# Routed block results written to rows of their own and summed at the end, with the shared expert's instructions interleaved

## The chip, the cores and the metric

The kernel runs on one core of a Trainium2 chip. The metric is the device time of one execution in microseconds (us). The engines of the core are named as the profile names them: PE (TensorE, matmuls), PEld (its weight loads), DVE (VectorE), ACT (ScalarE), POOL (GpSimd) and SP (SyncE, which here only issues DMAs). Engines run their own instruction streams and meet at semaphores.

## The reference, cut to what matters

The input x has 4 sequences of 512 tokens with 256 features, T = 2048 tokens. First comes an attention layer with 16 heads over a context; its output is added to x. Then comes the layer that the change touches, a mixture of experts on the normalised tokens xf:

```python
scores = softmax(xf @ gate_w.T); _, idx = top_k(scores + gate_b, 2)       # 8 experts, 2 choices a token
rw[t, idx] = scores[t, idx]                                                  # weight of each choice
expert(x) = silu((x @ w1 + b1) * (x @ w3 + b3)) @ w2 + b2                    # 256 -> 352 -> 256
out = x + sum_e rw[t, e] * expert_e(xf[t]) + shared_expert(xf[t])
```

All is float32. Each token takes part in two of the eight routed experts and in the one shared expert.

## The kernel before, in words

Constants of the code: B = 4 sequences, TB = 4 tiles of P = 128 tokens in a sequence, NT = 16 tiles, KC = 2 slices of the 256 features, F = 352 hidden features in FC = 3 chunks (128, 128, 96), E = 8 experts, TOP_K = 2.

**Attention** takes the first 304 us of the span and is not touched. Its last steps leave xres (x plus the attention output, in SBUF) and xn (its normalised rows, each followed by four extra columns: two for the weights, one for the first choice's expert code, one for the token's number). The order of all work is written out by hand, engine by engine, and nothing reorders it.

**The shared stage** runs next. On PE it is `sh_up(b, c)`, the two first products of chunk c for sequence b (512 tokens), into a pair of PSUM banks that alternates with the number 3b + c; and `sh_down(b)`, the product with sw2 into banks 6 and 7. Between them ACT does `sh_first` (bias on the first product), DVE `sh_product` (second product plus bias, times the first) and ACT `sh_silu`; DVE's `sh_add(b, half)` adds the result of sh_down to xres and increments s_y1. `sh_up` number n waits for product n-2, and `sh_down(b)` for the three silus of its sequence. The buffer sh_z has two parts, so product n also waits for silu n-2.

Mixed into this stage is the routing. The logits of sequences 0 to 2 are there at its start. `choose` finds the two experts, `weights` their weights, and `counts` (PE) with `take_counts` and `slots` (DVE) give each token and choice a slot row in DRAM, sorted by expert. The last sequence follows later: PE adds its output projection, DVE normalises it (`norm_rstd`, `norm_apply`), PE does `router_transpose` and `router_product`, and DVE a second `choose`, `weights` and `slots`. POOL scatters every tile twice into `slot_rows` by indirect DMA (L601): 24 scatters after the first `slots`, 8 more after the second. `block_table` then cuts the sorted rows into 39 blocks of 128 rows of one expert each. Meanwhile SP loads all expert weights (L459 to L466), writes padding rows behind each expert's rows (L473), and copies xres to the DRAM tensor `sums` (`sums_start`, L484), sequence by sequence as the shared result is added.

**The block loop** does one block in each step. SP loads 128 slot rows (L480), PE transposes them (L1497), multiplies by w1 and w3 of the block's expert (L1506), transposes the hidden values (L1515) and multiplies by w2 (L1523); DVE and ACT work between (L1194 to L1200, L730 to L743). DVE's `side` reads the extra columns of the rows: it finds out whether the row is its token's first or second choice, sets the weight `wslot` and the row number `token`. `results` (L1217) multiplies the block's result by `wslot` into e_o, which has two buffers. POOL then adds e_o to the rows `token` of `sums` by an indirect DMA with accumulation (L610). As two blocks may hold the same token, each of these waits until the one before has landed (s_add), and `results(n)` waits for the addition of block n-2.

**The end**: SP waits for both s_add semaphores and copies `sums` to the output with one DMA inside DRAM of 2 MB (L511).

## Time and profile before

| | us |
|---|---|
| median of 3 runs | 593.49 |
| lowest and highest | 589.96, 594.56 |
| profiled execution, its own time | 588.84 |
| its span in the profile | 587.1 |

| engine | busy us | share of the span |
|---|---|---|
| PE | 511.5 | 87% |
| PEld | 264.9 | 45% |
| DVE | 389.8 | 66% |
| ACT | 228.4 | 39% |
| POOL | 143.3 | 24% |

Times in rows count from the start of the span. The span is the part that the profile covers; the execution's own time has 1.74 us more around it. Busy time is no bound by itself: what counts is which wait ends last in each stage. The shared stage lies between about 304 and 392 us, the block loop between 394 and 578 us, and the output copy behind it.

### The profile page before, as it was taken

Reading aid. Unit: us, or ns where it says so; the run is one execution under the profiler, and the core shown is the slowest. Engines: PE = TensorE matmul, PEld = TensorE weight load, DVE = VectorE, ACT = ScalarE, POOL = GpSimd, SP = SyncE. Lnnn points to the kernel's source line nnn. Section 1 sums busy time; section 2 is a strip of 40 time slices with the busy share of each in tenths; the row PEclk is TensorE's granted clock in tenths of the full one; section 3 lists DMA queues with packets and bytes.
Section 4 is the critical chain, followed back from the end, with each engine's and each line's share of the span. In section 5 each row is a group of like instructions: output and inputs, shape, how many; then the busy total and the mean of one; then the engine's idle time right before and its main releaser. Section 6 shows DMA issues by size and latency. Waiting matters only on the chain.

```text
span 587.1 us, 9491 instructions
## 1 busy us (share of the span) xinstructions
PE 511.5 (87%) x2297; PEld 264.9 (45%) x2298; DVE 389.8 (66%) x965; ACT 228.4 (39%) x477; POOL 143.3 (24%) x134
## 2 busy tenths in 40 slices
PE   4689479999999999999895988979999999999950
PEld 2344112222332332233452744646777776666730
DVE  5888899999889979986459453125555545554530
ACT  2333105777566756657522232022323233232310
POOL 1134550011000001010002773002333333333331
PEclk9989858999999999999999699899999999999975
DMA  7569700432222423200049945112333433343325
GB/s 247 160 212 266 244 30 4 106 82 65 65 64 65 96 61 92 66 2 2 1 130 393 374 174 171 37 43 46 59 60 54 65 61 54 58 65 57 54 29 160
DMA packets 46524, 59.81 MB, mean 102 GB/s; under 512 B 7065, under 2 KB 41858, under 8 KB 46466
## 3 DMA queue, kind: packets, MB, share of 16 engines
q1 hardware_dynamic: 39346, 50.12, 29.1%
q0 software_dynamic: 7152, 9.38, 9.6%
q8 instruction: 12, 0.20, 0.1%
q14 instruction: 14, 0.11, 0.1%
HBM read 39.46 MB, written 21.99 MB: 105 GB/s over the span
## 4 chain that ended last, share of the span: by engine, by line
PE 50%; DMA 20%; DVE 17%; issue 6%; ACT 3%; SPq 1%; DVEq 1%; POOLq 0%; POOL 0%; ACTq 0%
DMA sums<-work,token 17%; PE ps L1338 9%; PE ps L1391 8%; PE ps L1441 6%; PE ps L1506 6%; DVE nmax L876 5%; PE ps L1314 5%; PE ps L1452 4%; PE ps L1523 3%; DVE work L1217 2%; ACT arena L670 2%; PE ps L1327 2%; DMA xres<-in_x 2%; PE ps L1364 2%; PE ps L1271 1%
## 5 line engine op out<-in xcount | busy, mean ns | idle before, releaser
L670 ACT ACTIVATE arena<-ps 128x512 f32<-128x512 f32 x256 | 135.4, 601 | 100.2 <-PE ps L1391 99.1
L876 DVE TENSOR_REDUCE nmax<-ps 128x1 f32<-128x512 f32 x256 | 161.3, 671 | 14.4 <-PE ps L1314 14.0
L1314 PE MATMUL ps<-arena 112*128 112x512 bf16 x256 | 101.4, 403 | 9.7 <-DVE nmax L876 8.6
L1506 PE MATMUL ps<-arena,work 128*128 x312 | 105.5, 461 | 0.7 <-ACT work L730 0.7
L1391 PE MATMUL ps<-arena 114*128 114x512 bf16 x256 | 96.4, 386 | 3.9 <-ACT arena L670 2.8
L610 POOL DMA_INDIRECT sums<-work,token x39 | 60.7, 1558 | 156.1 <-DVE work L1217 123.7
L1338 PE MATMUL ps<-arena 128*32 128x512 f32 x512 | 68.2, 604 | 1.0 <-DVE tA L898 1.0
L1506 PEld LDWEIGHTS ps<-arena,work 128*128 128x128 f32 x312 | 54.7, 190 | 22.0 <-issue 3.6
L1391 PEld LDWEIGHTS ps<-arena 114*128 114x128 bf16 x256 | 24.7, 98 | 81.1 <-ACT arena L670 49.0
L1523 PE MATMUL ps<-arena,work 128*128 (+1 forms) x234 | 57.7, 382 | 0.7 <-ACT work L743 0.7
L736 ACT ACTIVATE work<-work 128x352 f32<-128x352 f32 x39 | 19.4, 496 | 85.7 <-DVE work L1200 85.7
L1523 PEld LDWEIGHTS ps<-arena,work 128*128 128x128 f32 (+1 forms) x234 | 44.7, 191 | 13.1 <-issue 1.0
L567 POOL COPY arena<-arena 128x256 f32<-128x256 f32 x16 | 11.1, 696 | 147.1 <-PE ps L1338 147.1
L1314 PEld LDWEIGHTS ps<-arena 112*128 112x128 bf16 x256 | 25.2, 99 | 42.8 <-DVE nmax L876 25.7
L1441 PE MATMUL ps<-work,sw_sb 128*128 128x512 f32 (+1 forms) x96 | 42.3, 595 | 0.0
L1217 DVE TENSOR_SCALAR work<-ps,wslot 128x256 f32<-128x256 f32 x39 | 18.9, 484 | 35.1 <-DMA sums<-work,token 34.0
L1194 DVE TENSOR_TENSOR work<-ps,arena 128x352 f32<-128x352 f32 x39 | 20.5, 525 | 31.4 <-issue 18.6
L601 POOL DMA_INDIRECT slot_rows<-xn,slot x32 | 31.0, 968 | 25.7 <-DVE slot L1096 16.3
L1452 PE MATMUL ps<-sw_sb,work 128*128 128x256 f32 (+1 forms) x96 | 26.5, 441 | 6.7 <-ACT work L705 4.4
L1196 DVE TENSOR_TENSOR work<-ps,arena 128x352 f32<-128x352 f32 x39 | 20.2, 518 | 15.4 <-PE ps L1506 15.4
L697 ACT ACTIVATE work<-ps,sb_sb 128x512 f32<-128x512 f32 (+1 forms) x12 | 8.2, 686 | 56.2 <-PE ps L1441 56.2
L741 ACT ACTIVATE work<-ps 128x256 f32<-128x256 f32 x39 | 14.9, 383 | 35.0 <-PE ps L1515 35.0
(156 smaller groups left out, 539.0 us busy)
## 6 DMA issues: line engine op xcount, KB each, us to landing
arena<-q_parts SPq DMA_DIRECT2D x32, 192.0 KB, 3.7
arena<-k_parts SPq DMA_DIRECT2D x32, 192.0 KB, 4.0
arena<-in_L_ffn_w SPq DMA_DIRECT2D x16, 352.0 KB
work<-slot_rows SPq DMA_DIRECT2D x39, 130.0 KB, 2.1
arena<-in_L_ffn_b SPq DMA_DIRECT2D x2, 1408.0 KB
xres<-in_x SPq DMA_DIRECT2D x4, 512.0 KB, 7.6
work<-in_ctx SPq DMA_DIRECT2D x4, 512.0 KB, 7.0
arena<-in_L_ffn_w SPq DMA_DIRECT2D x8, 256.0 KB
```

Source lines behind the costliest of these rows:

```text
L601: pool.indirect_dma_start(out=xs_dram, out_offset=bass.IndirectOffsetOnAxis(ap=slot[:, k, j:j + 1], axis=0), in_=xn[:, j, :], in_offset=No ...
L610: pool.indirect_dma_start(out=acc_dram, out_offset=bass.IndirectOffsetOnAxis(ap=token[:, n % 4:n % 4 + 1], axis=0), in_=e_o[:, n % 2, :], ...
L670: act.activation(probs[:, GH * (t % 2) + j, :], ps[:, BS2 + S2_BANK[n], :], ACT.Exp).then_inc(s_exp, 1)
L876: dve.tensor_reduce(nmax[:, par, u:u + 1], ps[:, BR + bank, :], AX_X, ALU.max, negate=True).then_inc(s_rc, 1)
L1217: dve.tensor_scalar(e_o[:, par, :], ps[:, 6 + par, 0:D], wslot[:, q:q + 1], None, ALU.mult).then_inc(s_oe, 1)
L1314: pe.matmul(ps[:, BR + bank, :], q_st[0:SR, slot_, j, P * c:P * c + P], k_st[0:SR, slot_, j, :], start=True, stop=True).then_inc(s_rp, 1)
L1338: ins = pe.matmul(ps[32 * j:32 * j + 32, BPV, :], v_grp[:, g % 2, t, j, :], probs[:, 4 * (t % 2) + j, :], start=(t == 0), stop=(t == TB - 1))
L1391: pe.matmul(ps[:, BS2 + S2_BANK[n], :], k_st[0:SR + 2, g, j, P * t:P * t + P], q_st[0:SR + 2, g, j, :], start=True, stop=True).then_inc(s_ ...
L1441: ins = pe.matmul(ps[0:rows, 2 * (n % 2) + half, :], sw13_sb[:, k, F * half + P * c:F * half + P * c + rows], x2T[:, b, k, :], start=(k == ...
L1452: ins = pe.matmul(ps[:, 6 + j // 2, D * (j % 2):D * (j % 2) + D], sh_hT[0:rows, c, P * j:P * j + P], sw2_sb[0:rows, c, :], start=(c == 0), ...
L1506: ins = pe.matmul(ps[:, 1 + 2 * par + half, 0:F], xbT[:, par, k, :], w13_sb[:, ex, k, F * half:F * half + F], start=(k == 0), stop=(k == K ...
L1523: ins = pe.matmul(ps[:, 6 + par, 0:D], e_hT[0:rows, par, c, :], w2_sb[0:rows, ex, c, :], start=(c == 0), stop=(c == FC - 1))
```

## The change: what it does

Two things are changed. **Results**: `sums` is replaced by a DRAM tensor `results` with one row for each token and choice (4096 rows) and rows for padding. The token's number in a slot row is now a float with NT p + j for the token in partition p of tile j, and T is added for a second choice (the scatter's rows carry it with T added, and `side` subtracts T where the row is a first choice). POOL's indirect DMA per block has no accumulation and no wait for the one before; `results(n)` waits for the write of block n-2. The copies of xres to `sums` are gone. The padding rows get their number from a second, 4-byte-wide DMA, at the start for the spare blocks and again behind each expert's rows. At the end SP gathers the two choices' rows into SBUF with 8 DMAs of 512 KB, DVE adds each sequence's two parts to xres (two instructions a sequence, in the order of the gathers), and SP writes each sequence to the output.

**Order**: on PE, ACT and DVE the instructions of the shared stage are put in another order; their number and shapes stay. On PE it is now: sh_up(0,0), output projection, counts, sh_up(0,1), (0,2), (1,0), sh_down(0), router_transpose, sh_up(1,1), router_product, sh_up(1,2), (2,0), counts, sh_down(1), sh_up(2,1), (2,2), (3,0), sh_down(2), sh_up(3,1), (3,2), x_transpose(0), sh_down(3), x_transpose(1), and then the first block's products.

```diff
-    out_v = out.rearrange("b s d -> (b s) d").rearrange("(p r) d -> p (r d)", p=P)
+    out_v = out.rearrange("b (j p) d -> b p j d", p=P)
 
 
     q_dram = nc.dram_tensor("q_parts", (B, 3 * NG, DK, GH * S), BF16).ap()
     k_dram = nc.dram_tensor("k_parts", (B, 3 * NG, DK, GH * S), BF16).ap()
     xs_dram = nc.dram_tensor("slot_rows", (SPARE + SPARE_BLOCKS * P, XW), F32).ap()
-    acc_dram = nc.dram_tensor("sums", (T + P, D), F32).ap()
+    res_dram = nc.dram_tensor("results", (TOP_K * T + (E + SPARE_BLOCKS) * P, D), F32).ap()
...
+        gath = arena[:, 0:TOP_K * NT * D].rearrange("p (k j d) -> p k j d", k=TOP_K, j=NT)
...
-            sp.dma_start(xs_dram[SPARE:SPARE + SPARE_BLOCKS * P, :].rearrange("(n p) d -> p n d", p=P),
-                         zrow[:, :].rearrange("p (a d) -> p a d", a=1).to_broadcast([P, SPARE_BLOCKS, XW])).then_inc(s_zero, 16)
-            sp.dma_start(acc_dram[T:T + P, :], zrow[:, 0:D]).then_inc(s_init, 16)
+            spare = xs_dram[SPARE:SPARE + SPARE_BLOCKS * P, :].rearrange("(n p) d -> p n d", p=P)
+            sp.dma_start(spare[:, :, 0:XW - 1], zrow[:, :].rearrange("p (a d) -> p a d", a=1).to_broadcast(
+                [P, SPARE_BLOCKS, XW - 1])).then_inc(s_zero, 16)
+            sp.dma_start(spare[:, :, XW - 1:XW], pad_row[:, E:E + SPARE_BLOCKS].rearrange("p (n a) -> p n a", a=1)).then_inc(s_zero, 16)
...
-                sp.dma_start(xs_dram[bass.ds(behind, P), :], zrow[:, :]).then_inc(s_zero, 16)
+                sp.dma_start(xs_dram[bass.ds(behind, P), 0:XW - 1], zrow[:, :]).then_inc(s_zero, 16)
+                sp.dma_start(xs_dram[bass.ds(behind, P), XW - 1:XW], pad_row[:, e:e + 1]).then_inc(s_zero, 16)
...
-            def sums_start(b):
-                sp.wait_ge(s_y1, 1 + 2 * b + 2)
-                sp.dma_start(acc_dram[S * b:S * b + S, :].rearrange("(j p) d -> p j d", p=P),
-                             xres[:, TB * b:TB * b + TB, :]).then_inc(s_init, 16)
-
 
             AHEAD = 4
             sp.wait_ge(s_blk, 1)
             first_of = [first_slot(n) for n in range(2)]
-            sums_start(0)
-            sp.wait_ge(s_zero, 16 + 16 * E)
+            sp.wait_ge(s_zero, 32 + 32 * E)
             sp.wait_ge(s_scat, 16 * TOP_K * NT)
             for n in range(2):
                 rows_in(n, n, first_of[n])
-            for b in range(1, B):
-                sums_start(b)
             for n in range(2, AHEAD):
                 rows_in(n, n % 2, first_slot(n))
...
-            sp.wait_ge(s_add[0], 16 * ((MAX_BLOCKS + 1) // 2))
-            sp.wait_ge(s_add[1], 16 * (MAX_BLOCKS // 2))
-            sp.dma_start(out_v, acc_dram[0:T, :].rearrange("(p r) d -> p (r d)", p=P)).then_inc(s_out, 16)
-            sp.wait_ge(s_out, 16)
+            sp.wait_ge(s_res[0], 16 * ((MAX_BLOCKS + 1) // 2))
+            sp.wait_ge(s_res[1], 16 * (MAX_BLOCKS // 2))
+            for b in range(B):
+                for k in range(TOP_K):
+                    sp.dma_start(gath[:, k, TB * b:TB * b + TB, :],
+                                 res_dram[T * k:T * k + T, :].rearrange("(p j) d -> p j d", p=P)[:, TB * b:TB * b + TB, :]
+                                 ).then_inc(s_g[b], 16)
+            for b in range(B):
+                sp.wait_ge(s_fin, b + 1)
+                sp.dma_start(out_v[b], xres[:, TB * b:TB * b + TB, :]).then_inc(s_out, 16)
+            sp.wait_ge(s_out, 16 * B)
...
-            pool.iota(xn_i[:, :, D + 3], [[P, NT]], base=0, channel_multiplier=1).then_inc(s_const, 1)
-            pool.wait_ge(s_const, 11)
-            pool.iota(zrow[:, :].bitcast(I32)[:, D + 3:XW], [[1, 1]], base=T, channel_multiplier=1).then_inc(s_const, 1)
+            pool.iota(xn[:, :, D + 3], [[1, NT]], base=T, channel_multiplier=NT,
+                      allow_small_or_imprecise_dtypes=True).then_inc(s_const, 1)
+            pool.iota(pad_row[:, :], [[P, E + SPARE_BLOCKS]], base=TOP_K * T, channel_multiplier=1,
+                      allow_small_or_imprecise_dtypes=True).then_inc(s_const, 1)
...
-            pool.wait_ge(s_init, 16 * (B + 1))
             for n in range(MAX_BLOCKS):
                 pool.wait_ge(s_oe, n + 3)
-                if n:
-                    pool.wait_ge(s_add[1 - n % 2], 16 * ((n + 1) // 2))
                 pool.indirect_dma_start(
-                    out=acc_dram, out_offset=bass.IndirectOffsetOnAxis(ap=token[:, n % 4:n % 4 + 1], axis=0),
-                    in_=e_o[:, n % 2, :], in_offset=None, compute_op=ALU.add).then_inc(s_add[n % 2], 16)
+                    out=res_dram, out_offset=bass.IndirectOffsetOnAxis(ap=token[:, n % 4:n % 4 + 1], axis=0),
+                    in_=e_o[:, n % 2, :], in_offset=None).then_inc(s_res[n % 2], 16)
...
             sh_first(0, 2)
             sh_silu(0, 1)
+            sh_silu(0, 2)
+            sh_first(1, 0)
             x2T_evac(B - 1, 4)
-            sh_silu(0, 2)
+            sh_first(1, 1)
+            sh_silu(1, 0)
             exp_logits(1, NT - TB, NT)
-            for b in range(1, B):
+            sh_first(1, 2)
+            sh_silu(1, 1)
+            sh_silu(1, 2)
+            for b in range(2, B):
...
             norm_var(last + 2 * TB)
+            sh_product(0, 1)
+            norm_rstd(last + 2 * TB, 2 + B)
+            norm_apply(last + N_LN, 0, NT - TB)
+            sh_product(0, 2)
             take_counts(0, 0, NT - TB)
             slots(0, NT - TB)
-            norm_rstd(last + 2 * TB, 2 + B)
-            norm_apply(last + N_LN, 0, NT - TB)
-            sh_product(0, 1)
-            sh_product(0, 2)
+            sh_product(1, 0)
+            sh_add(0, 0)
+            sh_add(0, 1)
+            sh_product(1, 1)
             logits(B - 1, B, 4)
             dve.wait_ge(s_gl, 2)
             shift_logits(NT - TB, NT)
             choose(1, NT - TB, NT)
+            sh_product(1, 2)
             weights(NT - TB, NT)
-            sh_add(0, 0)
-            sh_add(0, 1)
-            sh_product(1, 0)
             take_counts(1, NT - TB, NT)
             slots(NT - TB, NT)
             dve.tensor_copy(fill[:, :], cum[:, NT, :]).then_inc(s_fill, 1)
-            sh_product(1, 1)
-            sh_product(1, 2)
+            sh_product(2, 0)
             block_table()
-            sh_add(1, 0)
-            sh_add(1, 1)
-            for b in range(2, B):
-                for ch in range(FC):
-                    sh_product(b, ch)
+            for b in range(1, B):
                 for half in range(2):
                     sh_add(b, half)
+                if b + 1 < B:
+                    for ch in range(1, FC):
+                        sh_product(b + 1, ch)
+                if b + 2 < B:
+                    sh_product(b + 2, 0)
...
-                dve.tensor_copy(token[:, q:q + 1], row[:, D + 3:XW].bitcast(I32))
                 dve.wait_ge(s_first, n + 1)
+                dve.tensor_scalar(token[:, q:q + 1], first[:, q:q + 1], -float(T), row[:, D + 3:XW], ALU.mult, ALU.add)
...
-                    dve.wait_ge(s_add[par], 16 * r)
+                    dve.wait_ge(s_res[par], 16 * r)
...
+            for b in range(B):
+                js = slice(TB * b, TB * b + TB)
+                dve.wait_ge(s_g[b], 16 * TOP_K)
+                dve.tensor_tensor(xres[:, js, :], xres[:, js, :], gath[:, 0, js, :], ALU.add).then_inc(s_sum, 1)
+                dve.wait_ge(s_sum, b + 1)
+                dve.tensor_tensor(xres[:, js, :], xres[:, js, :], gath[:, 1, js, :], ALU.add).then_inc(s_fin, 1)
...
+            sh_up(1, 0)
+            pe.wait_ge(s_cntc, 1)
+            sh_down(0)
             pe.wait_ge(s_lastx, 2)
             router_transpose(B - 1, 4)
+            sh_up(1, 1)
             router_product(B - 1, 4)
-            pe.wait_ge(s_cntc, 1)
-            sh_down(0)
-            sh_up(1, 0)
+            sh_up(1, 2)
+            sh_up(2, 0)
             counts(1, NT - TB, NT)
-            sh_up(1, 1)
-            sh_up(1, 2)
             pe.wait_ge(s_cntc, 2)
             sh_down(1)
-            for b in range(SB, B):
-                for c in range(FC):
+            for b in range(2, B):
+                for c in range(1, FC):
                     sh_up(b, c)
-                sh_down(b)
+                if b + 1 < B:
+                    sh_up(b + 1, 0)
+                    sh_down(b)
 
             pe.wait_ge(s_ew, 16 * (3 * E + 4))
             pe.wait_ge(s_blk, 1)
             pe.wait_ge(s_gl, 2)
-            pe.wait_ge(s_z1, FC * B)
+            pe.wait_ge(s_z1, FC * B - 1)
...
+            sh_down(B - 1)
             x_transpose(1, 1, 0)
             ex_first = expert_of(0)
+            pe.wait_ge(s_z1, FC * B)
```

## Rows read from the trace of the kernel before

**Rows 1.** The page, part 4: shares of the chain that ended last.

```profile
DMA sums<-work,token 17%; PE ps L1338 9%; PE ps L1391 8%; PE ps L1441 6%; PE ps L1506 6%; DVE nmax L876 5%; PE ps L1314 5%; PE ps L1452 4%; PE ps L1523 3%; DVE work L1217 2%; ACT arena L670 2%; PE ps L1327 2%; DMA xres<-in_x 2%; PE ps L1364 2%; PE ps L1271 1%
```

**Rows 2.** Chain of waits in the shared stage: start us, us, what.

```profile
309.50 6.93 PE ps L1441 x16
316.43 5.79 issue
322.22 1.96 PE ps L1355 x8
...
324.85 3.58 PE ps L1364 x16
328.43 8.29 PE ps L1452 x24
...
367.37 7.14 PE ps L1452 x24
...
387.03 5.46 PE ps L1452 x24
```

**Rows 3.** Busy time by stretch: us, engines' busy us, PE clock, DMA share, GB/s.

```profile
309.00:316.40 7.40, 7.15 (x18) 2.82 (x18) 6.78 (x28) 2.60 (x3) 0.00 (x0) 1.00 1.07 393
322.00:328.40 6.40, 5.49 (x25) 5.12 (x25) 1.44 (x3) 3.52 (x5) 4.88 (x6) 0.50 1.08 341
399.60:433.40 33.80, 33.80 (x154) 24.93 (x153) 18.51 (x55) 10.51 (x33) 10.98 (x7) 1.00 0.34 54
578.00:581.00 3.00, 0.00 (x0) 0.00 (x0) 0.00 (x0) 0.00 (x0) 0.00 (x0) 0.50 0.97 350
```

**Rows 4.** Chain of waits in the block loop: the first products, and eight steps between two rows.

```profile
394.39 2.64 PE ps L1506 x8
399.65 1.19 PE ps L1506 x4
...
433.46 1.19 PE ps L1506 x4
```

**Rows 5.** Timeline of POOL: start us, us, instruction, idle before and releaser.

```profile
358.39 0.96 POOL L601 DMA_INDIRECT slot_rows<-xn,slot  x1 [0.30 <-issue]
403.43 1.61 POOL L610 DMA_INDIRECT sums<-work,token  x1 [44.08 <-DVE work L1217]
...
574.59 1.56 POOL L610 DMA_INDIRECT sums<-work,token  x1 [2.87 <-DMA sums<-work,token]
```

**Rows 6.** Timeline of SP: padding writes, the first row loads, the output copy.

```profile
345.18 8.32 SPq L473 DMA_DIRECT2D slot_rows<-zrow  x8
...
361.02 0.89 SPq L480 DMA_DIRECT2D work<-slot_rows  x2
...
578.11 0.62 SPq L511 DMA_DIRECT2D out_x<-sums  x1
```

**Rows 7.** Timeline of DVE, from the first slots to the block table.

```profile
314.20 0.35 DVE L1083 COPY cnt<-ps 128x192 f32<-128x192 f32 x1
...
318.44 0.18 DVE L1096 CAST slot<-slotf 128x24 int32<-128x24 f32 x1
...
322.05 1.39 DVE L1019 SCALAR_TENSOR_TENSOR work<-ps,sb_sb,work 128x512 f32<-128x512 f32 x2
328.47 0.19 DVE L1009 COPY lg<-ps 128x32 f32<-128x32 f32 x1 [5.03 <-PE ps L1364]
...
333.96 0.69 DVE L1027 TENSOR_TENSOR xres<-ps,xres 128x512 f32<-128x512 f32 x1
...
348.58 0.15 DVE L1100 TENSOR_TENSOR total<-cum 128x8 f32<-128x8 f32 x1
...
354.14 1.44 DVE L1027 TENSOR_TENSOR xres<-ps,xres 128x512 f32<-128x512 f32 x2
```

**Rows 8.** DMA issues: size in KB and median us from issue to landing.

```profile
work<-slot_rows SPq DMA_DIRECT2D x39, 130.0 KB, 2.1
...
sums<-xres SPq DMA_DIRECT2D x4, 512.0 KB, 3.1
```

More of the change, by code:

```diff
@@ L70, in xattn_moe_kernel @@
         xn = sb("xn", [P, NT, XW])
-        xn_i = xn[:, :, :].bitcast(I32)
         wq_sb = sb("wq_sb", [P, KC, D])
@@ L193, in xattn_moe_kernel @@
         token = sb("token", [P, 4], I32)
-        zrow = sb("zrow", [P, XW])
+        zrow = sb("zrow", [P, XW - 1])
+        pad_row = sb("pad_row", [P, E + SPARE_BLOCKS])
         ps = stack.enter_context(nc.psum_tensor("ps", [P, 8, 512], F32))
@@ L282, in xattn_moe_kernel @@
         s_first = sem("s_first")
-        s_init = sem("s_init")
-        s_add = [sem(f"s_add{r}") for r in range(2)]
+        s_res = [sem(f"s_res{r}") for r in range(2)]
+        s_g = [sem(f"s_g{b}") for b in range(B)]
+        s_sum = sem("s_sum")
+        s_fin = sem("s_fin")
         s_out = sem("s_out")
```

## The prediction

> **What bounds the kernel now.** I read three views. The chain that ended last gives its largest share, 17%, to the accumulating DMAs into `sums` [rows 1]. That share is no gain yet: the question is what would hold the loop without them. The chain in order of time answers it. Early in the block loop the chain is all PE, with eight steps from 399.65 to 433.46, so 4.226 us a step [rows 4], and in that stretch PE is busy for all of its 33.8 us at a granted clock of 1.00, the level of 2.4 GHz [rows 3]. POOL's additions go from 403.43 to 574.59 in 38 intervals [rows 5], so 4.504 us each. So the additions are slower than PE by 0.28 us a block: PE runs ahead until the two buffers are full and then goes at their pace. Third, the stage before: from 309.50 to the first block product at 394.39 [rows 2, 4] PE has only some 63 us of work in 85 us. The reader should see two kinds of loss: idle time (5.79 us before router_transpose, 2.2 before each later sh_down), and work that took longer at a lower clock (sh_down took 8.29 and 7.14, but 5.46 at its fastest) [rows 2]. The 8.29 begins in a stretch whose granted clock was 0.50, the level of 1.2 GHz [rows 3], right behind the idle of 5.79 us.
>
> **Part 1, the shared stage.** PE's instructions are the same in number. At the full clock: eleven sh_up (the first lies before 309.50) at 3.465 (6.93 for two) = 38.1; four sh_down at 5.46 = 21.8; router_transpose and router_product, halved from 1.96 and 3.58 since they ran at 0.50, = 2.8; counts and transposes 0.4 [rows 2]. Sum 63.1. What is left to find is the waits, by following the new order with the rows' durations:
>
> sh_up(1,0) starts at 316.43, where PE sat idle before. It needs product (0,1), which DVE now does right after norm_var, by 315.0. It ends at 319.9. sh_down(0) needs silu (0,2): DVE does product (0,1) 0.7, rstd and norm_apply 3.6 (318.44 to 322.05, less the cast) [rows 7], then product (0,2) 0.7, ended near 319.4, and silu ends at 320.0. Wait 0.2. It ends at 325.5; router_transpose 326.5 (xn was ready at 318.6); sh_up(1,1) 330.0, which hides ACT's copy of x2T; router_product 331.9; sh_up(1,2) 335.3; sh_up(2,0) 338.8. Under the last two DVE does logits, choose and weights, 5.5 us (328.47 to 333.96 [rows 7]) and one product, and take_counts follows the second counts: wait 0.3. sh_down(1) from 339.2 to 344.7; its silus are done by 338.6, ACT's table switch included. sh_up(2,1), (2,2), (3,0) to 355.1: product (2,1) comes behind slots (to 341.6), product (2,0) and block_table (5.6) and two adds (1.4) [rows 7], at 350.2, and is wanted at 351.6. sh_down(2) to 360.5, sh_up(3,1), (3,2) to 367.4. Only the last sh_down still has the old wait: from its last sh_up through ACT, DVE and ACT, 2.2 us as before 367.37 and 387.03. In it x_transpose(0) and its ACT copy are hidden. Waits in all: 0.2 + 0.3 + 2.2 = 2.7. So the first block product starts at 309.5 + 63.1 + 2.7 = 375.3 in place of 394.39: **-19.1**.
>
> The cover for that: the rows of block 0 have to be there. DVE does the first `slots` (4.3 us from 314.20 [rows 7]) behind 0.7 + 3.6 + 0.7 = 5.0 us of moved work, so POOL's 32 scatters, a queue without other waits, end 5.0 later: the last starts at 363.4, lands 2.63 later (358.39 to 361.02 [rows 5, 6]) at 366.1, and the rows load in 2.1 [rows 8], so at 368.2. PE asks at 367.4; the 0.8 falls into the 2.2 wait. On SP the padding is 16 DMAs in place of 8 (8.32 us for eight [rows 6]); even at the old price each it is 16.6 from 342, and 2.1 to land, 361: hidden by the scatters. Twin DMAs of 4 bytes have no row. I take nothing for them; the bound is the 2.1 of a row load, eight times in series, 17 us behind 361, of which some 11 would show. Between nothing and 11, nothing is nearer: the 130 KB beside each twin lands in the same 2.1 in which latency is most. The removed copies of xres (L484) were waiting for the shared adds and cost PE nothing.
>
> **Part 2, the loop.** Before: from 394.39 to the landing of the last addition at 578.11, 183.7. Now: 9.04 to POOL's first DMA (403.43), 38 steps at 4.226 = 160.6, less 1.2 since the last block has no next products between its own, and 2.63 for a plain indirect write to land, as the last scatter. Sum 171.1: **-12.6**. The write of block n-2 has 8.45 us to land before e_o is wanted. POOL takes 0.96 a write [rows 5] where it took 1.56, within 4.2. DVE's `token` now follows `first`, 0.1 us in a stretch where DVE is busy 18.5 of 33.8 us [rows 3]; the next add had 0.6 us to spare. SP's four early row loads lose the copies between them; the loads of blocks 2 and 3 still follow `side`, as before.
>
> **Part 3, the end.** Before: 578.11 to 587.1, 9.0. Now 4.19 MB of gathers. Reads of weights into SBUF went at 393 GB/s [rows 3], so 10.7, and a DMA of 512 KB alone landed in 3.1 [rows 8], 1.33 of it stream, so 1.8 of latency: 12.5. Then the last sequence's two adds: from 0.69 for 512 columns [rows 7], 1.2 to 1.4 for 1024, so 2.6; the three others keep pace with their gathers (2.67 each). The output DMA has the shape of the old copy to `sums`, 3.1 [rows 8], and 0.8 closes the span as before. Sum 19.0: **+10.0**. Bounds: at the 350 GB/s of the old output copy [rows 3] +1.3 more; if the early outputs push the last gathers back, 2.7 more. The Trainium skill (DMA: Bandwidth & Descriptors, Specifications) puts the HBM limit of a core at about 358 GB/s, which would make the gathers 11.7, 1.0 us more than I take; the trace's 393 in a stretch of HBM reads is above it, so the row decides.
>
> **Sum.** -19.1 - 12.6 + 10.0 = -21.7: span 565.4, and the profiled execution 588.84 becomes 567.1. That execution was 0.8% under the median of 593.49; from the median it is 571.8. The median is what will be measured, and the faster execution stands for some spread below it: I say 571.
>
> **Rivals.**
> - *The rows come late.* The scatters or paddings become what the loop waits for. For it: the margin is 1.4 us, the scatters start 5.0 later, and there are 1,024 more small writes beside them. Against: the DMA share was 1.07 and 1.08 while the weights loaded [rows 3], and the scatters kept their pace through that. Between 3 us (scatters) and the bound of 11 for the twins: 574 to 582. Chance 12%, one in four of it the twins. The Trainium skill (same page, same section) says that below 512 B the DMA engines read, modify and write; the twins are that case, and no row here shows its price.
> - *The loop keeps the pace of 4.50.* The indirect write would hold it without accumulation. Then 10.5 comes back: 582. For it: the pace is POOL's interval and no row shows a plain write in the loop. Against: the scatters follow each other every 1.25 us with no wait for a landing (the last of 32 starts 39.9 after the slots are cast [rows 5, 7]). Chance 7%.
> - *The lower clock stays.* The idle of 2.2 before the last sh_down remains, and behind one such idle sh_down took 7.14, 1.7 too many [rows 2]; other stretches of the 63 us could fall as well. Price 1.7 to 7: 573 to 578. Chance 10%.
> - *The end is dear and the kernel is slower.* The gathers would not stream but land one behind the other like the row loads, 130 KB in 2.1 us [rows 8], 62 GB/s: 67 us instead of 12.5, so 626. The gains are eaten where the gathers take 34 us, and it is slower by over 1% from 40 us, or 105 GB/s, down. Against: 512 KB landed in 3.1, so most of the 2.1 is latency, and all eight are issued without a wait. Chance 3%.
> - *Nothing changes*, as the new order is stalled elsewhere by the same 19 us and the end takes its worst: 588 to 598. For it, every queue is in order and one late product stops three engines; against, the closest margin I found is 1.4. Chance 4%, 3 of it within 1%.
>
> My forecast, 565 to 576, has 64%. The range of 563 to 583 takes in the late rows, the slow loop and the clock, and leaves out the last two and what may be better than 563. A measurement of this kernel tells about 1% from no change: faster by more 0.93, within 0.03, slower 0.04.
>
> **What would show it.** In the profile after: no idle above 1 us on PE between 309 and 367, and a clock of 1.00 there; the first L1506 product near 375; the loop at 4.23 a step with PE busy throughout; POOL's DMA_INDIRECT at about 1.0 us and never waiting for a landing; 13 us from the last write to the last gather, 19 to the end. It would be wrong if x_transpose(0) or the first steps wait for a DMA, if POOL's writes land later than two steps, or if the span ends more than 22 us behind the last write.

## The result, and the profile after

The changed kernel takes 568.32 us, the median of 4 runs (567.23 to 569.83), against 592.24 (589.96 to 594.56) for the kernel before: ratio 0.9598, 95% interval 0.9548 to 0.9648. The forecast was 571 in a range of 563 to 583. The profiled execution took 567.44 with a span of 565.7; the forecast's sum had 567.1 and 565.4.

The page's part 4 (shares of the chain that ended last) has lost the DMAs into `sums` that led it [rows 1]. The two products of the block loop lead now, and the gathers stand at 2%. The page follows this chain back only to about 379 us, a third of the span, so its shares are not to be held against those of before one by one:

```profile
PE ps L1526 16%; PE ps L1543 9%; PE ps L1535 2%; DMA arena<-results 2%; PE ps L1517 1%; SPq L510 1%; DMA results<-work,token 0%; DVE xres L1253 0%; DVE xres L1255 0%; POOL results L612 0%; DVE work L1210 0%; ACT work L744 0%; DVE work L1227 0%; POOLq L61 0%
```

**The shared stage.** PE's timeline from the first counts to the first block product (start us, us, instruction, idle before it and releaser), to be held against [rows 2]:

```profile
310.28 0.20 PE L1447 MATMUL ps<-selb,tri 128*128 128x96 bf16 x1 [1.30 <-DVE selb L1077]
...
310.37 10.53 PE L1458 MATMUL ps<-work,sw_sb 128*128 128x512 f32 x24
320.87 5.43 PE L1469 MATMUL ps<-sw_sb,work 128*128 128x256 f32 x24
...
330.45 1.85 PE L1381 MATMUL ps<-gw_sb,work 128*128 128x8 f32 x16
...
339.67 5.46 PE L1469 MATMUL ps<-sw_sb,work 128*128 128x256 f32 x24 [0.39 <-DVE cnt L1091]
344.96 10.46 PE L1458 MATMUL ps<-work,sw_sb 128*128 128x512 f32 x24
355.26 5.36 PE L1469 MATMUL ps<-sw_sb,work 128*128 128x256 f32 x24
360.46 7.03 PE L1458 MATMUL ps<-work,sw_sb 128*128 128x512 f32 x16
369.64 0.41 PE L1517 MATMUL ps<-ident,work 128*128 128x128 f32 x2 [2.15 <-DMA work<-slot_rows]
369.90 5.43 PE L1469 MATMUL ps<-sw_sb,work 128*128 128x256 f32 x24
...
375.39 3.71 PE L1526 MATMUL ps<-arena,work 128*128 x12
```

The reader should see one idle time of 0.39 and one of 2.15 between 310 and 375, and every sh_down at 5.4, where before two of the four took 7.14 and 8.29. From the counts product to the first block product it is 65.1 us in place of 85.1 (309.3 to 394.4). The stretches confirm the clock (us, busy us of PE, PEld, DVE, ACT and POOL, PE clock, DMA share, GB/s), beside the 0.50 of [rows 3]:

```profile
320.90:339.20 18.30, 18.30 (x74) 11.55 (x74) 10.82 (x45) 7.61 (x11) 11.11 (x12) 1.00 1.05 350
384.00:418.00 34.00, 34.00 (x154) 25.04 (x153) 19.95 (x58) 10.62 (x33) 7.67 (x8) 1.00 0.22 63
552.40:555.40 3.00, 0.00 (x0) 0.00 (x0) 2.58 (x3) 0.00 (x0) 0.00 (x0) 0.50 1.02 414
```

**The loop.** POOL's indirect DMAs (busy ns min/median/max, first and last start, and their time to landing), to be held against [rows 5]:

```profile
L612 POOL DMA_INDIRECT results<-work,token x39: 958/958/961, 384.4 to 544.0; - x39
DMA to landing us min/median/max: 2.4/2.9/3.2
```

They go with PE now: in the second stretch above PE is busy for all of its 34.0 us at a clock of 1.00. In the chain the same place of a step stands at 385.31 and, eight steps on, at 419.18: 4.234 a step.

**The end.** The timelines of SP and DVE:

```profile
546.40 3.89 SPq L510 DMA_DIRECT2D arena<-results  x8
554.03 8.68 SPq L515 DMA_DIRECT2D out_x<-xres  x4
...
551.52 1.22 DVE L1253 TENSOR_TENSOR xres<-xres,arena 128x1024 f32<-128x1024 f32 x1 [7.82 <-DMA arena<-results]
...
559.82 1.23 DVE L1253 TENSOR_TENSOR xres<-xres,arena 128x1024 f32<-128x1024 f32 x1 [0.47 <-DMA arena<-results]
561.08 1.22 DVE L1255 TENSOR_TENSOR xres<-xres,arena 128x1024 f32<-128x1024 f32 x1
```

The last gather is there at 559.8, 13.4 us after the last write has landed at 546.40; two adds take 2.5, and the last output and the close 3.4. That is 19.3 in place of 9.0.

### The profile page after: what moved, and what is told of

Read it like the earlier page. It is cut to its first block and busy times, and to the rows that moved or that the text cites. A ratio compares the mean times of both kernels' runs of the same rounds, so it can differ in the third digit from the quotient of the medians.

```text
span 565.7 us, 9491 instructions
## 1 busy us (share of the span) xinstructions
PE 502.6 (89%) x2297; PEld 261.0 (46%) x2298; DVE 405.3 (72%) x973; ACT 228.4 (40%) x477; POOL 120.3 (21%) x134
## 5 line engine op out<-in xcount | busy, mean ns | idle before, releaser
L612 POOL DMA_INDIRECT results<-work,token x39 | 37.4, 959 | 142.0 <-DVE work L1227 142.0
L1543 PEld LDWEIGHTS ps<-arena,work 128*128 128x128 f32 (+1 forms) x234 | 44.5, 190 | 13.1 <-issue 1.0
L1458 PEld LDWEIGHTS ps<-work,sw_sb 128*128 128x128 f32 (+1 forms) x96 | 17.0, 181 | 21.9 <-issue 21.8
```

The source lines that it names most:

```text
L612: pool.indirect_dma_start(out=res_dram, out_offset=bass.IndirectOffsetOnAxis(ap=token[:, n % 4:n % 4 + 1], axis=0), in_=e_o[:, n % 2, :], ...
L1458: ins = pe.matmul(ps[0:rows, 2 * (n % 2) + half, :], sw13_sb[:, k, F * half + P * c:F * half + P * c + rows], x2T[:, b, k, :], start=(k == ...
L1543: ins = pe.matmul(ps[:, 6 + par, 0:D], e_hT[0:rows, par, c, :], w2_sb[0:rows, ex, c, :], start=(c == 0), stop=(c == FC - 1))
```

## The experiments

To compare kernels whose executions differ, I cut every profile at four points: the counts product, the first block product, the start of POOL's last indirect DMA in the loop, and the end of the span. All figures are us of the profiled execution; "pace" is the mean of the 38 intervals between POOL's DMAs, and "landing" their median time from issue.

| kernel | counts at | shared stage | loop | end | span | pace | landing |
|---|---|---|---|---|---|---|---|
| before | 309.3 | 85.1 | 180.2 | 12.5 | 587.1 | 4.51 | 3.8 |
| before_look_a | 308.9 | 86.3 | 182.2 | 13.1 | 590.5 | 4.56 | 3.8 |
| before_look_b | 311.6 | 85.9 | 181.0 | 12.5 | 591.0 | 4.53 | 3.8 |
| after | 310.3 | 65.1 | 168.6 | 21.7 | 565.7 | 4.20 | 2.9 |
| after_again | 308.9 | 66.6 | 168.6 | 21.7 | 565.8 | 4.20 | 3.0 |
| order_only | 314.6 | 65.0 | 182.6 | 12.7 | 574.9 | 4.54 | 3.8 |
| results_only | 312.5 | 85.9 | 168.2 | 22.0 | 588.6 | 4.20 | 2.9 |
| plain_chained | 312.8 | 66.8 | 168.6 | 21.8 | 570.0 | 4.20 | 3.0 |
| accumulate_unchained | 311.8 | 65.0 | 172.5 | 23.3 | 572.6 | 4.29 | 3.8 |
| up_after_down | 311.2 | 71.1 | 168.5 | 21.6 | 572.4 | 4.20 | 3.0 |
| split_last_down | 311.3 | 64.4 | 168.5 | 21.8 | 566.0 | 4.20 | 3.0 |
| add_per_gather | 311.7 | 66.4 | 168.5 | 21.7 | 568.3 | 4.20 | 3.0 |
| bf16_results | 311.1 | 65.0 | 168.5 | 18.8 | 563.4 | 4.20 | 2.8 |
| best | 308.6 | 64.4 | 168.5 | 20.6 | 562.1 | 4.20 | 2.8 |

The first column varies by 6 us between executions of kernels whose code up to there does the same attention work. The ratio of whole times is thus no guide for a difference of 2 us; the columns behind the first are.

**after_again** is the changed kernel once more. Expected were a ratio of 0.955 to 0.965 and a span of 565 to 566; it came to 0.959 (0.9545 to 0.9635) and 565.8.

**order_only** is the kernel before with the four hunks of the change that reorder ACT, DVE and PE, and nothing else.

> The kernel before with the new order of the shared stage alone; results are still accumulated into sums and copied out. My theory, that the parts add: the first block product moves from 394.4 to about 375.3 us, the loop keeps its pace of 4.50 us (183.7 us from the first product to the landing of the last addition) and the end its 9.0 us, so the span is near 568 us, 19 less than before, ratio 0.968. Rival, that the two parts need each other (the loop's early row loads are queued on SP behind the copies of xres, which wait for the last shared add): the loop starts late or loses time in its first steps, and the gain is 12 us or less.

Ratio 0.9631 (0.9574 to 0.9689), median 573.74. The shared stage is 65.0, the loop 182.6 and the end 12.7: the stage is that of the changed kernel, the loop is 0.4 above the longest of the three looks at the kernel before, and the end is among theirs. The first theory holds, the interaction does not show. The span is 574.9, not 568: the attention ended 5.3 us later in this execution (314.6), and the loop took 2.4 more than in the first look at the kernel before, against 1.0 less in the stage.

**results_only** is the change without those four hunks.

> The kernel before with the new way of the results alone, in the old order of the shared stage. My theory: the first block product stays at 394.4, the loop takes 171.0 us to the landing of the last write and the end 19.3, so the span is near 584.7, 2.4 less than before, ratio 0.996. Rival, that the results part carries most of the whole gain of 21.4 us: span 570 or less. Second rival, that without the new order it is a loss: the end costs 10.3 more and the loop gives back less than that, ratio 1.00 to 1.01.

Ratio 0.9888 (0.984 to 0.9937), median 589.24. The stages are as the first theory has them (85.9, 168.2, 22.0), and both rivals fall, but the gain is larger than 0.996: the interval excludes it. A good part of it lies not in this kernel but in the base: counted from the counts product its profile has 276.1 us, 1.7 to 5.5 under the three looks at the kernel before (277.8, 281.6, 279.4), where the medians are 5.9 apart. What is left is not explained. The table's stages add up: the shared stage gives about -20, the loop -12 to -14, the end +9. Counted in the same way order_only has 260.3 and the kernel before 279.6 in the mean, so the two parts together would leave 256.8, and after and after_again have 255.4 and 256.9. By the ratios alone the parts would give 0.952 for the measured 0.9598, a gap that is no larger than the three intervals allow.

**plain_chained** and **accumulate_unchained** take apart what held the old loop: the wait for the landing, or the accumulation.

```diff
 # plain_chained: POOL, in the block loop
                 pool.wait_ge(s_oe, n + 3)
+                if n:
+                    pool.wait_ge(s_res[1 - n % 2], 16 * ((n + 1) // 2))
 # accumulate_unchained: POOL; results filled with zeros by one DMA before the expert weights
+            pool.wait_ge(s_init, 16)
-                    in_=e_o[:, n % 2, :], in_offset=None).then_inc(s_res[n % 2], 16)
+                    in_=e_o[:, n % 2, :], in_offset=None, compute_op=ALU.add).then_inc(s_res[n % 2], 16)
```

> The changed kernel, but POOL again waits for the landing of each indirect write before it issues the next; the writes stay plain. If the landing of an accumulating DMA (3.7 us and some 0.7 to get going again) sets the old pace of 4.50, a chain of plain writes takes 2.4 to 2.9 + 0.7 = 3.1 to 3.6 a block, under PE's 4.22: pace and span as in the changed kernel, ratio 0.96, span 565 to 567. Rival, that being chained costs by itself whatever is written: pace 4.4 to 4.5 and some 8 to 10 us more, span about 575, ratio 0.976.

> The changed kernel, but each block's indirect DMA accumulates into its own rows (filled with zeros earlier, while the DMA engines are idle near 280 to 300 us), without waiting for the one before. If only the wait for the landing held the loop, PE's pace of 4.22 stays: the span is 1 to 2 us longer than the changed kernel's for the slower last landing, 567 us, ratio 0.963. Rival, that accumulating itself is what is slow (in the DMA engines or on POOL, 1.56 us each): pace 4.4 or more and the span 574 or more, ratio 0.975.

The first came to 0.959 (0.9529 to 0.9651), the second to 0.9661 (0.9603 to 0.9719). Their POOL groups:

```profile
L614 POOL DMA_INDIRECT results<-work,token x39: 958/958/961, 388.6 to 548.2; - x39
```

```profile
L617 POOL DMA_INDIRECT results<-work,token x39: 1553/1557/1612, 386.3 to 549.3; - x39
```

With order_only this is all four combinations at the same order of the shared stage: chained additions 4.54, additions alone 4.29, chained writes 4.20, writes alone 4.20. One thing more differs: order_only adds to the shared rows of `sums`, the others go to rows of their own. So of the 0.34 us a block some 0.25 comes only when both are there: a landing of 3.8 and then 0.7 to the next issue is more than PE's 4.23, a landing of 3.0 and 0.7 is less. The wait by itself costs nothing; my theory for that kernel holds. The additions without the wait cost 0.09 a block (3.9 us in the loop, where I expected none) and 1.6 in the end. The 3.9 stands in the trace as a slower first product in every second step, at the place where PE's hardware loop turns over:

```profile
449.79 1.42 PE ps L1531 x4
...
454.24 1.19 PE ps L1531 x4
...
458.54 1.45 PE ps L1531 x4
...
463.02 1.18 PE ps L1531 x4
```

These are rows of the chain (start us, us), one of each step: 1.42 and 1.45 alternate with 1.19 and 1.18. In the changed kernel the slower one is 1.21 to 1.25. An accumulating DMA in flight is not enough for it: the kernel before has them too, and as long as PE sets its pace that place takes no longer than 1.23 (chain of the kernel before):

```profile
406.35 1.23 PE ps L1506 x4
...
448.61 1.22 PE ps L1506 x4
```

What slows it in accumulate_unchained was not tried and stays open.

**up_after_down** takes one swap back, to separate idle time from the clock.

```diff
-            sh_up(1, 0)
             pe.wait_ge(s_cntc, 1)
             sh_down(0)
+            sh_up(1, 0)
```

> The changed kernel, but on PE sh_up(1,0) stands behind sh_down(0) again, so that PE is idle from the end of sh_up(0,2) until silu (0,2), some 3.5 us. If only the idle time itself counts, the first block product is 3.3 to 3.5 us later than at 375.4 (with the last wait still hiding the rows), near 378.8, and the span is 569. If the idle also takes the granted clock down to the lower level for the work behind it, as in the kernel before behind its 5.79 us, sh_down(0) takes 7 to 8.3 in place of 5.4 and router work doubles: first product 381 to 385, span 571 to 575.

Ratio 0.9662 (0.9604 to 0.9719). PE's timeline, and then the stretch of the sh_down:

```profile
311.28 7.10 PE L1458 MATMUL ps<-work,sw_sb 128*128 128x512 f32 x16
321.77 8.18 PE L1469 MATMUL ps<-sw_sb,work 128*128 128x256 f32 x24 [3.39 <-DVE cnt L1091]
```

```profile
321.70:329.90 8.20, 8.13 (x25) 6.74 (x26) 3.13 (x16) 0.00 (x0) 3.35 (x4) 0.65 1.09 322
```

An idle of 3.39 us, and the 24 products behind it take 8.18 in place of 5.43 at a granted clock of 0.65 over the stretch, between the levels of 1.2 and 2.4 GHz. The stage is 71.1 in place of 65.1: 3.4 idle and 2.75 clock, less 0.15 elsewhere. The second theory holds for sh_down(0), but not for the router work, which I had expected to double: router_transpose and router_product took 1.04 and 1.85, as in the changed kernel. The Trainium skill (TensorE: Matmul & The Clock Gate, Part 1: The HAM clock gate) has the array's clock fall to half when PE has been idle and return when it has been busy; by that rule a gap is paid twice, and the trace agrees, with 3.4 and 2.75 us.

**before_look_a** and **before_look_b** are the unchanged kernel before.

> The kernel before, unchanged, looked at again. The profiled execution on which the prediction rests took 588.8 us, while most executions take 590 to 597. If the difference lies in the attention stage (the counts product starts at 309.3 in the first look), this look shows it later, at 310 to 316, with stretches of a granted clock below 1.00 between 260 and 300 us, and the same 85 us from there to the first block product. Rival: it lies in the shared stage, which then takes more than 86 us, so that the new order saves more than the 20 us seen between the first two profiles.

> The same once more, for a second sample: counts product at 310 to 316, 85 us from there to the first block product, 4.50 us a block.

They took 592.28 and 592.72. Neither expectation was the whole of it. The counts product came at 308.9 and 311.6. The shared stage took 86.3 and 85.9, since the clock fell at other places: in look a after two idles of 2.2 us, not one.

```profile
348.55 7.11 PE L1452 MATMUL ps<-sw_sb,work 128*128 128x256 f32 x24 [2.26 <-issue]
...
368.18 5.46 PE L1452 MATMUL ps<-sw_sb,work 128*128 128x256 f32 x24 [2.22 <-ACT work L705]
...
386.16 7.14 PE L1452 MATMUL ps<-sw_sb,work 128*128 128x256 f32 x24 [2.22 <-ACT work L705]
```

And the loop took 182.2 and 181.0, with landings of up to 4.5 and 4.7 us where the first look had 4.2. So the execution that the prediction was built on was a mild one of the kernel before, by 1.6 to 3.2 us in the two stages that the change shortens.

**add_per_gather** and **bf16_results** ask what binds the end. Both are the changed kernel with these edits.

```diff
 # add_per_gather
-        s_g = [sem(f"s_g{b}") for b in range(B)]
+        s_g = [[sem(f"s_g{b}{k}") for k in range(TOP_K)] for b in range(B)]
-                dve.wait_ge(s_g[b], 16 * TOP_K)
+                dve.wait_ge(s_g[b][0], 16)
...
+                dve.wait_ge(s_g[b][1], 16)       # ahead of the second add
 # bf16_results, besides (e_o and gath become bf16 too)
-    res_dram = nc.dram_tensor("results", (TOP_K * T + (E + SPARE_BLOCKS) * P, D), F32).ap()
+    res_dram = nc.dram_tensor("results", (TOP_K * T + (E + SPARE_BLOCKS) * P, D), BF16).ap()
```

> The changed kernel, but each of the eight gathers has its own semaphore, so that DVE adds the first choice's rows of a sequence while the second's are on their way. The end is bound by the stream of gathers: after the last one only one add of 1.2 us is left instead of two, so the span is 1.2 us shorter, 564.4. Rival, that DVE's eight adds of 1.22 are the bound from the first landing on: then starting them one gather earlier gives about the same 1.2, but the adds would stand back to back; a third, that the outputs queue behind the gathers and hide it all: no change.

> As the one before, and the weighted block results are rounded to bf16 for their way through DRAM (e_o, results and the gathered copy; the sum stays float32). The gathers move half the bytes, 5.0 us in place of 10. By my theory DVE's eight adds of 1.22 us, back to back from the first landing, become the bound: the end takes about 15.8 us in place of 19.3, span near 562. Rival, that the stream is all that counts: 6 us less, span 559.5. Rival on the other side, that the add with a bf16 operand or the shorter rows (512 bytes) are slower: no gain over the one before.

The first: 0.957 (0.9529 to 0.9612), the changed kernel beside it (after_again) 0.959 (0.9545 to 0.9635). No gain, and the end is 21.7 in both. The last gather was there at most 13.5 us after the first issue, as in the changed kernel (13.4); only one add followed; the first output went out 6.5 us after the first gather in place of 7.6; and yet the outputs closed no earlier:

```profile
549.03 4.00 SPq L510 DMA_DIRECT2D arena<-results  x8
555.55 8.56 SPq L515 DMA_DIRECT2D out_x<-xres  x4
...
562.49 1.22 DVE L1256 TENSOR_TENSOR xres<-xres,arena 128x1024 f32<-128x1024 f32 x1
```

From that add's end at 563.7 to the end of the span at 568.3 it is 4.6 us, where it was 3.4. So the first two theories fall and the third, outputs behind gathers in the same DMA engines, fits: 4.19 MB in and 2.10 MB out are 6.29 MB in 19.3 us, of which the first 1.8 and the last 0.8 are no stream; 377 GB/s over the rest. The stretches go the same way (columns as above): the DMA share is 1.00 or more from 552 to 566, also when the adds are done.

```profile
558.00:561.00 3.00, 0.00 (x0) 0.00 (x0) 2.81 (x3) 0.00 (x0) 0.00 (x0) 0.50 1.01 401
563.70:566.00 2.30, 0.00 (x0) 0.00 (x0) 0.01 (x1) 0.00 (x0) 0.00 (x0) 0.50 1.09 385
```

No run took the outputs away, so it is argued and not shown that they hold the end.

bf16_results, which adds in float32 as before, came to 0.9528 (0.9484 to 0.9572), end 18.8, so 2.9 less. Here DVE's adds stand nearly back to back from 550.05 to 560.0, 3.2 us after the first issue, and 3.4 close the span; 16.5 us after the last landing in place of 19.3, where I expected 15.8 by DVE's eight adds and 13 by the stream alone. So DVE is the bound there, and the DMA share is down to 0.85 from 556 to 560:

```profile
550.05 1.23 DVE L1253 TENSOR_TENSOR xres<-xres,arena 128x1024 f32<-128x1024 f32 x1 [5.72 <-DMA arena<-results]
...
558.80 1.22 DVE L1256 TENSOR_TENSOR xres<-xres,arena 128x1024 f32<-128x1024 f32 x1
```

**split_last_down** begins the last sh_down with work that is ready.

```diff
-            x_transpose(0, 0, 0)
-            sh_down(B - 1)
+            pe.wait_ge(s_h1, FC * B - 1)
+            pe.wait_ge(s_y1, 2 * B - 1)
+            last_down((0, 2), (0, 1))            # tiles 0 and 2, chunks 0 and 1
+            x_transpose(0, 0, 0)
+            pe.wait_ge(s_h1, FC * B)
+            last_down((0,), (2,)); last_down((1,), (0, 1, 2)); last_down((2,), (2,)); last_down((3,), (0, 1, 2))
```

> The changed kernel, but the last sh_down begins with the first two chunks of two of its four tiles (1.8 us of PE work), which need only the silus that are done 0.9 us earlier; x_transpose(0) stands behind them. If the 2.2 us of idle before the last sh_down are a chain through ACT and DVE that other work can fill, the first block product comes 0.9 to 1.8 us earlier counted from the counts product (63.2 to 64.1 in place of 65.0), and the granted clock does not fall behind it, which cost up to 1.6 in some executions. Rival: the rows of block 0 (2.1 to 2.4 us from issue to landing) are what is waited for, then x_transpose(0) waits for them all the same and nothing is gained.

Ratio 0.96 (0.9572 to 0.9628). The stage took 64.4, 0.7 less than after's 65.1 and 2.2 less than after_again's 66.6, just short of the 0.9 I expected at least:

```profile
369.99 1.97 PE L1467 MATMUL ps<-sw_sb,work 128*128 128x256 f32 x8 [1.49 <-ACT work L707]
371.79 0.38 PE L1526 MATMUL ps<-ident,work 128*128 128x128 f32 x2
```

The transpose waits for nothing now, and the remaining idle of 1.49 is the chain through ACT. In best, which has the same edit, the stage is again 64.4. In the time of the whole kernel it can't be told from nothing.

**best** puts bf16_results and split_last_down together and gives POOL the adds of one sequence of four.

```diff
+            js = slice(TB, 2 * TB)               # POOL, behind its last indirect DMA
+            pool.wait_ge(s_g[1][0], 16)
+            pool.tensor_tensor(xres[:, js, :], xres[:, js, :], gath[:, 0, js, :], ALU.add).then_inc(s_psum, 1)
...
+            for b, ready, at in ((0, s_fin, 1), (2, s_fin, 2), (1, s_pfin, 1), (3, s_fin, 3)):   # SP, outputs
...
-            for b in range(B):                   # DVE
+            for i, b in enumerate((0, 2, 3)):
```

> The bf16 results with an add per gather, the split last sh_down, and POOL takes both adds of one of the four sequences. DVE's adds in the end go from 8 to 6, 7.5 us back to back from the first landing; by the rate of POOL's 256-column product (0.62) an add of 1024 columns takes it 2.5 us, 5 for both, beside DVE. The end then takes 14.0 us in place of 16.5, with 1 to 1.8 from the split: span near 560, ratio 0.947. Rival: POOL and DVE hold each other up when both read and write SBUF, the adds stretch, and the end is no shorter than 16 us; ratio 0.951 or more.

Ratio 0.9532 (0.9502 to 0.9562), the same as bf16_results, and the end is 20.6, so 1.8 longer than there. The rival was right, since the adds stretched. The timelines of DVE and POOL show it:

```profile
548.27 1.23 DVE L1264 TENSOR_TENSOR xres<-xres,arena 128x1024 f32<-128x1024 f32 x1
550.73 1.82 DVE L1261 TENSOR_TENSOR xres<-xres,arena 128x1024 f32<-128x1024 f32 x1 [1.24 <-DMA arena<-results]
552.59 3.02 DVE L1264 TENSOR_TENSOR xres<-xres,arena 128x1024 f32<-128x1024 f32 x1
```

```profile
549.15 2.31 POOL L619 TENSOR_TENSOR xres<-xres,arena 128x1024 f32<-128x1024 f32 x1 [6.68 <-DMA arena<-results]
551.55 2.98 POOL L622 TENSOR_TENSOR xres<-xres,arena 128x1024 f32<-128x1024 f32 x1
```

DVE's adds of 1.23 became 1.82 and 3.02 while POOL worked. Each of the two ended 1.1 us behind one of POOL's (552.55 behind 551.46, 555.61 behind 554.53), which is about its usual length. The Trainium skill (SBUF — State Buffer, SBUF: two separate sides) calls the port pair of the two engines an exclusive lock that whichever instruction starts first holds to its end, a DVE instruction with two SBUF inputs against a GpSimd one that reads SBUF among the cases; by that rule DVE stood still until POOL's add was done, and the trace agrees, with the 1.1 left over each time.

That is not all of the 1.8. DVE's last add ended 14.2 us after the first gather was issued, where bf16_results had 13.2, so the adds account for 1.1. The other 0.7 lies behind them: SP waits for sequence 2 before it sends POOL's sequence 1, the DMA share is 0.09 from 553 to 556, and the outputs then take 4.1 behind the last add in place of 3.4.

## Why the prediction was right, and where it was not

- *The shared stage, -19.1.* From the counts product it is 65.1, and the forecast had 66.0 (309.3 to 375.3): within 0.9. Most of the 0.9 is the price of sh_down: 5.46 runs to the end of its last product, but the next instruction begins 5.2 to 5.3 behind its start, which is 0.8 less for the four. The cause is shown for one gap: up_after_down puts it back and gets 3.4 of idle and 2.75 of clock. The waits came as worked out, but for sh_down(0), which waited for nothing (forecast 0.2), and the clock was 1.00 throughout.
- *The cover for it.* Here a step missed. I had block 0's rows there at 368.2, 1.4 us before they were wanted. They came at 369.6, and x_transpose(0) did wait for them, 2.15 us, which I had named as a sign of being wrong. The scatters ended 1.2 later (attention was 1.0 later, so 0.2 of it is mine), and the row load took 2.4, not 2.1. PE's wait for the last silu ended at 369.65, and sh_down(3) began at 369.90: the late rows cost 0.25. What I gave as margin was used up, and that it cost so little is luck: only the second wait beside it, for the silu, hid the rest.
- *The clock behind the last wait.* I gave it 1.7 us at 10%. after_again has it, in PE's timeline:

```profile
368.16 0.66 PE L1517 MATMUL ps<-ident,work 128*128 128x128 f32 x2 [2.07 <-DMA work<-slot_rows]
368.62 6.82 PE L1469 MATMUL ps<-sw_sb,work 128*128 128x256 f32 x24
```

  Behind the idle the last sh_down took 6.82 in place of 5.43, and the stage 66.6. It comes and goes between executions of one kernel: of the eight profiles that have this last wait, three had a slow sh_down(3) (6.71 in plain_chained, 6.82 here, 7.14 in add_per_gather) and the others took 5.36 to 5.46. So it belongs into the sum with about three eighths of its price, 0.5 us, and not among the rivals at 10%.
- *The loop, -12.6.* From the first product to the landing of the last write 375.39 to 546.40, 171.0, where the sum had 171.1. The mechanism (PE at 4.23 is the next bound) is shown by the changed kernel and plain_chained, both at 4.20. With accumulate_unchained they also show that I named it too simply: most of the old pace was neither the accumulation nor the wait, but the landing of an accumulating DMA inside a wait.
- *The end, +10.0.* It was +10.3: the gathers 13.4 for my 12.5, two adds 2.5 for 2.6, and 3.4 for 3.9. The 0.9 on the gathers is probably the early outputs that run among the last gathers (the first was issued at 554.03), for which I gave a bound of 2.7 more; no run shows it apart.
- *The sum.* Span 565.7 for 565.4. That it is so near is in part luck: the attention ended 1.0 later than in the kernel before and the end took 0.3 more, and the stage took 0.9 and the loop 0.1 less. The median is 2.7 under my 571 and the ratio 0.9598 for my 0.962, and the two looks at the kernel before give the likely reason: the profile that I subtracted from was 1.6 to 3.2 us milder than theirs in the two stages that shrink. I had carried the difference to the median (0.8%) over as if all of it lay outside the change.

Of the rivals, two came in part: the rows were late and cost 0.25, and the lower clock came in some executions. The loop did not keep its old pace, the DMAs of the end moved up to 414 GB/s, and the end was not dear.

A version that beats the kernel before and the changed one is bf16_results at 0.9528; it pays with block results rounded to bf16. In float32, split_last_down is the changed kernel with 0.7 to 2.2 us less in its stage, which the whole time does not show.

## What to carry to other kernels

A share in the chain says where to look, not what is to be won: subtract the pace of the next bound, here PE's 4.23 from 4.50 a block. An accumulating DMA was cheap here (0.09 us a block) until its landing stood in a chain (0.34). Giving each contribution its own row takes it out of the chain; the gather at the end has to be paid for, here 10 us, by bytes over the DMA rate with the outputs counted in. Fill a gap on PE with any product that is ready, since the gap can be paid a second time in the clock behind it.

## What the runs showed of the hardware that I had not expected

- An idle of 3.4 us on PE was followed by the lower clock in its one case, and 5.8 in all three looks and in results_only; idles of 2.0 to 2.4 were followed by it in some cases and not in others, within one execution. In add_per_gather two short ones close together, 1.40 and 0.41, stood before an sh_down of 7.14.
- An accumulating indirect DMA landed in 3.8 us (median) and a plain one in 2.9; POOL was busy with the first for 1.56 and with the second for 0.96.
- DVE and POOL adding in SBUF at the same time took 1.82 and 3.02 for DVE's 1.23.
- The attention stage, the same in all kernels, ended anywhere between 308.6 (best) and 314.6 (order_only). The granted clock of its last 50 us is a part of it, first best and then order_only:

```profile
260.00:310.00 50.00, 45.81 (x264) 21.61 (x263) 29.70 (x87) 23.45 (x45) 3.12 (x5) 1.00 0.18 59
```

```profile
260.00:310.00 50.00, 47.63 (x257) 20.52 (x257) 25.85 (x68) 23.48 (x46) 3.76 (x6) 0.90 0.06 17
```

It is not all: before_look_b and accumulate_unchained had 1.00 in the same stretch and ended at 311.6 and 311.8. Both had the lower clock earlier, a mean of 0.81 in their first 100 us, where best had 0.85. What sets it off in one execution and not in another stays open.
